# The list scheduler's modelled hop between engines goes from 0.2 to 0.1, and the layer norm's loads of x get a semaphore of their own

### What is the reference?

```python
xn = _layernorm(x, axis=-1)                     # x: (8, 4096, 1024)
x = x + attn(xn) + ffn(xn)
# attn: q, k (short convolution, silu, l2 norm), v, beta, g; per step t and head:
#   Hkk = decay*Hkk + w*k k^T;  Hkv = decay*Hkv + w*k v^T
#   solve (Hkk + lamb) s = q with 15 CG iterations;  o = s Hkv
#   then an rms norm over each head and @ Wo
# ffn: xn @ (W + up_aux @ lora_up @ lora_down @ down_aux)^T + b
```

### What was edited?

The 4 loads of x for the layer norm of each chunk are recorded with `wdma` on slot 7, which nothing else uses, and no longer with `dma`. They and the residual's loads of x list `rSTG` also as read. The scheduler's tie window and its hop between engines, both in modelled us, are read from the environment and are not set there in these runs: the window stays 0.01, and the hop becomes 0.1 where it was 0.2. The order of instructions on any engine of the kernel can follow from that.

```diff
@@ the scheduler's constants
+_SCHED_WIN = float(os.environ.get("SCHED_WIN", "0.01"))
+_SCHED_HOP = float(os.environ.get("SCHED_HOP", "0.1"))
@@ _schedule
-            while h and h[0][0] <= t0 + 0.01:
+            while h and h[0][0] <= t0 + _SCHED_WIN:
...
-            lat = 0.0 if (eng[i] == eng[k] or eng[i] == "d") else 0.2
+            lat = 0.0 if (eng[i] == eng[k] or eng[i] == "d") else _SCHED_HOP
@@ layer norm, for each of 4 tiles of a chunk
-                dma(xs, x_d[t0 + tt * 128:t0 + (tt + 1) * 128, :], writes=(rSTG,))
+                wdma(xs, x_d[t0 + tt * 128:t0 + (tt + 1) * 128, :], 7,
+                     reads=(rSTG,), writes=(rSTG,))
@@ tail, for each of 8 residual pieces of a chunk
                     dma(stg[:, (tt % 2) * CH:(tt % 2 + 1) * CH],
                         x_d[t0 + tt * 128:t0 + (tt + 1) * 128,
-                            mh * 512:(mh + 1) * 512], reads=(), writes=(rSTG,))
+                            mh * 512:(mh + 1) * 512], reads=(rSTG,),
+                        writes=(rSTG,))
```

More of the change, by code:

```diff
@@ L2 @@
 import heapq
+import os
 import numpy as np
```

### What did one profiled run look like?

One profiled execution on the slowest core, in us unless ns is written; L12 is line 12 of the kernel. 1 busy time (PEld: TensorE's weight loads), 2 busy tenths in 40 slices (PEclk: granted clock), 3 DMA queues, 4 the chain that ended last, 5 costly groups with the idle time before them and its releaser, 6 DMA issues.

```text
span 12237.0 us, 170301 instructions; the slowest of 8 cores (12225.1 to 12237.0 us)
## 1 busy us (share of the span) xinstructions
PE 6331.4 (52%) x53936; PEld 2434.3 (20%) x53936; DVE 7427.8 (61%) x12917; ACT 3468.6 (28%) x3730; POOL 1015.2 (8%) x484
## 2 busy tenths in 40 slices
PE   0145555545555555555555455555555555555555
PEld 0012222122221222122221222212222122212222
DVE  3037665576656666476664766566664666647665
ACT  0012332123321333213331233213332133321332
POOL 0000110001100111001110011001110011100110
PEclk9985555555555555655556555565555555565555
DMA  2010000100010000100001000100001000010000
GB/s 76 25 34 6 1 1 25 32 1 1 1 39 18 1 1 1 50 6 1 1 7 48 3 1 1 35 21 1 1 1 46 10 1 1 1 50 4 1 1 25
DMA packets 173488, 177.92 MB, mean 15 GB/s; under 512 B 94470, under 2 KB 102859, under 8 KB 172608
## 3 DMA queue, kind: packets, MB, share of 16 engines
q1 hardware_dynamic: 172608, 167.04, 4.8%
HBM read 139.46 MB, written 27.26 MB: 14 GB/s over the span
## 4 chain that ended last, share of the span: by engine, by line
DVE 40%; PE 27%; ACT 15%; issue 10%; DMA 7%; DVEq 1%; ACTq 0%; SPq 0%
PE pq L396 19%; DVE landb L411 9%; ACT stg L459 8%; PE pq L400 7%; DVE ptl L411 5%; DVE land L429 5%; DVE q1b L411 4%; ACT abcs L463 4%; DVE sqbf L411 3%; DVE rst L411 3%; DVE bsn L424 2%; DVE sqbf L424 2%; PE pq L407 2%; DMA out<-sqbf 2%; DVE khsc L416 1%
## 5 line engine op out<-in xcount | busy, mean ns | idle before, releaser
L463 ACT CAST abcs<-pq 128x1024 bf16<-128x1024 f32 x960 | 971.5, 1012 | 3579.1 <-PE pq L396 3534.9
L467 POOL TENSOR_TENSOR xst<-xst,q1b 128x1024 bf16<-128x1024 bf16 x480 | 1015.0, 2115 | 11125.5 <-DVE q1b L411 11125.5
L411 DVE TENSOR_TENSOR ptl<-abcs,pq 128x1024 bf16<-128x1024 bf16 x480 | 586.4, 1222 | 1611.7 <-PE pq L400 1569.4
L459 ACT ACTIVATE stg<-stg 4x1024 f32<-4x1024 f32 (+1 forms) x992 | 1046.1, 1054 | 1271.5 <-issue 566.3
L396 PE MATMUL pq<-landb,eloc 4*128 4x512 bf16 x1920 | 966.4, 603 | 627.7 <-DVE landb L411 627.7
L396 PE MATMUL pq<-sqbf,indl 128*4 128x512 bf16 x960 | 484.6, 607 | 1441.1 <-DVE sqbf L411 1441.1
L411 DVE TENSOR_TENSOR landb<-land,stg 4x1024 bf16<-4x1024 f32 x480 | 581.9, 1212 | 514.1 <-ACT stg L459 514.1
L459 ACT ACTIVATE stg<-pq 4x1024 f32<-4x1024 f32 x480 | 486.4, 1013 | 1388.9 <-PE pq L396 1370.7
L396 PE MATMUL pq<-epsrow,ones 1*4 1x512 bf16 x1024 | 516.6, 603 | 676.4 <-ACT stg L459 652.4
L396 PE MATMUL pq<-q1b,indl 128*4 128x512 bf16 x1024 | 520.7, 607 | 604.4 <-DVE q1b L411 604.4
L459 ACT ACTIVATE stg<-land 4x1024 f32<-4x1024 f32 x480 | 507.6, 1057 | 684.8 <-DVE landb L411 684.8
(11 more groups left out here) (130 smaller groups left out, 7910.7 us busy)
## 6 DMA issues: line engine op xcount, KB each, us to landing
wmt<-WQKVT_BF SPq DMA_DIRECT2D x192, 256.0 KB, 2.6
stg<-x SPq DMA_DIRECT2D x32, 512.0 KB
wrhs<-WO_BF SPq DMA_DIRECT2D x64, 256.0 KB, 2.6
stg<-x SPq DMA_DIRECT2D x64, 256.0 KB
wrhs<-WEFF_BF SPq DMA_DIRECT2D x64, 256.0 KB, 2.6
out<-sqbf SPq DMA_DIRECT2D x64, 256.0 KB
WQKVT_BF<-stg SPq DMA_DIRECT2D x24, 256.0 KB
stg<-Wq SPq DMA_DIRECT2D x8, 512.0 KB
```

What stands on the lines that cost most here:

```text
L411: return K.op("v", lambda e: e.tensor_tensor(out=out, in0=a, in1=b, op=op), reads, writes, out=out)
L459: return K.op("s", lambda e: e.activation(out=out, in_=in_, func=f, **kw), tuple(reads) + (CONSTS,), writes, out=out)
L463: return K.op("s", lambda e: e.copy(out=out, in_=in_), reads, writes, out=out)
L467: return K.op("p", lambda e: e.tensor_tensor(out=out, in0=a, in1=b, op=op), reads, writes, out=out)
```

### What were the times without the change?

| | us |
|---|---|
| time, median of 2 runs (12233.21 to 12237.66) | 12235.44 |
| the profiled execution's own time | 12238.53 |
| its span on the slowest core (core 3) | 12237.0 |
| spans of all cores | 12225.1 to 12237.0 |
| DVE busy | 7427.8 (61%) |
| PE busy | 6331.4 (52%) |
| ACT busy | 3468.6 (28%) |
| DMA traffic | 177.92 MB, mean 15 GB/s |

### What did the forecast say?

Most of the time was taken to be the CG loop, with VectorE gapless from csc to the next q1b product. 12235 - 7 + 48 gave about 12276 us, lowered to 12262 because the flip was only argued; range 12160 to 12340.

### Faster or slower?

Slower: a run takes 0.62% more time than it did.

| | before | after |
|---|---|---|
| time, median (lowest to highest) | 12235.28 us (12229.82 to 12240.68, 8 runs) | 12311.91 us (12306.19 to 12315.53, 9 runs) |
| ratio to before, 95% interval | | 1.0062 (1.0051 to 1.0073) |
| span, slowest core of the profile | 12237.0 us | 12310.4 us |
| DVE busy | 7427.8 us | 7893.8 us |
| PE busy | 6331.4 us | 6302.0 us |

The kernel became 77 us slower, 0.6%, which is clear of the noise and far under 2%. The lines of the changed kernel lie 3 or 4 further down: its L414 is the tensor product of VectorE that was L411, and its L399 the matmul that was L396.

The account below looks back on a forecast made before the run.

Parts of the forecast that it names:

- The exchange itself: CG loop: with the hop halved, landb becomes ready just after csc, inside the tie window, and goes ahead of q1b<-abcs,pst.
- landb would start some 0.1 us late: CG loop, VectorE behind csc: landb waits for its matmuls on sqbf, 480 x 0.1 = 48 us more.
- the orders of projection and layer norm: Projection and layer norm: their instruction orders may shift too, either way; priced at nothing.
- The semaphore: 7 chunk boundaries: layer norm's first sum stops waiting for the last output store; at most 11 us go, 7 taken.
- The way to the other side: CG loop: q1b<-abcs,pst leaves VectorE's gapless stretch, 288 us less, 11,950 us; chance of faster by over 2% 0.07.

### Why was the prediction right in its direction, and too small in its size?

- **The main cause.** In 464 of the 480 steps of the CG loop (8 chunks of 15 iterations over 4 pairs) two VectorE instructions changed places: landb<-pq,stg, which needs two matmuls on sqbf, now runs right behind the mask product csc, ahead of q1b<-abcs,pst, which needs nothing new. landb is not ready when csc ends and VectorE idles 0.20 us in a string of instructions that had no gap. With the two put back in the changed kernel it took 12194.13 us instead of 12311.91; with the two exchanged in the kernel before, and nothing else, it took 12352.75 us instead of 12235.37. The differences are 118 and 117 us.
- **The exchange itself was forecast, from the scheduler's own arithmetic.** In its formulas a VectorE product of 1024 columns is 0.10 + 1024 x 0.00095 = 1.0728 us and a matmul of 512 columns 0.03 + 512 x 0.0008 = 0.4396 us. Counted from the end of sqbf, csc ends at 1.0728, and landb is ready after two hops and two matmuls: at 1.2792 with a hop of 0.2, and at 1.0792 with 0.1. The difference of 0.0064 lies inside the tie window of 0.01, within which the scheduler takes the instruction with the longer remaining path, and that is landb. The new order has the exchange in 464 of the 480 steps, where the old one had it in none.
- **The step that was mis-sized: "landb would start some 0.1 us late", 48 us.** The prediction let landb start when its matmuls end. On the chip it starts 0.17 to 0.18 us after that (the matmuls end at 1944.96 + 1.01 = 1945.97 and landb starts at 1946.14; the profile models the ends of matmuls, so this part is rough, but not the time between two VectorE starts), so the instruction behind csc starts 1.41 to 1.42 us after csc where it was 1.14: 0.28 us late. Some 0.05 us of it come back further on, where ScalarE's first instruction follows its matmuls 1.16 us after their start and no longer 1.21. The usual step grew from 16.30 to 16.54 us, which for 464 steps is 111 us; by the starts of GpSimd's additions, one in each step, the eight loops together grew by 115 us (7710.9 to 7826.0 between the first and the last addition of each), and 118 were measured.
- **The second mis-sized step: the orders of projection and layer norm, "which I price at nothing".** They gained. With the exchange undone, the hop of 0.1 took 12194.13 us against 12229.36 with a hop of 0.2 and the same semaphores, 35 us less. The starts of GpSimd's additions, one in each step, show where, against the kernel with the new semaphore alone: the first of the kernel comes 15.7 us earlier, the seven stretches from a chunk's last addition to the next chunk's first are together 59.5 us shorter (3313.9 us and not 3373.4), and the eight loops, each from its first addition to its last, take 42.3 us of it back (7710.9 us and not 7668.6), 38 us of them in the loops' first steps, 21.3 us each and not 16.6. That leaves 33 of the 35 us. Which of the new orders there does it was not tried.
- **The semaphore: right, and small.** The forecast was that the first sum of the layer norm no longer waits for the last output store of the chunk before. It waits for its load only: between the first two chunks VectorE idled 4.06 us ahead of it and not 5.25. With the new semaphore alone the kernel took 12229.36 us, 6 us less than before (forecast: 7), but its interval, 0.9987 to 1.0006, does not exclude no change.
- **The sum.** -6 for the semaphore, -35 for the other new orders, and +118 for the exchange make +77 us; 12311.91 - 12235.28 = 76.6 us. The prediction had -7, 0 and +48, and went down to 12262 us because the exchange was only argued. The time lies in its range of 12160 to 12340 us, 50 us above its point, and that is in part luck: two errors have opposite signs. The exchange alone, without the gain that was not forecast, gave 12352.75 us, above the range.
- **The way to the other side did not come.** The prediction's strongest rival was that q1b<-abcs,pst leaves VectorE's string without gaps, for 288 us less. It moved, but to a place between land and the next q1b product, still inside that string.
- **A rival that the trace after offers falls.** The product ptl<-abcs,pst became 0.87 us longer (693 to 1567 ns), and that is most of VectorE's added busy time. With GpSimd's addition cut to 64 columns it fell back to 693 ns, and the time stayed at 12307.06 us: it stands ahead of an instruction that waits for ScalarE in any case.

### What carries over to other kernels?

A list scheduler that breaks ties by the remaining path takes its modelled latencies at their word: where one instruction is ready at once and a more urgent one within the tie window, a hop that is modelled too short puts the urgent one in front and a real wait into a string that had none. Take the two release times from the trace (here 0.15 us from VectorE to TensorE, 1944.81 to 1944.96, and 0.17 back, and 1.01 us for the pair of matmuls where the model has 0.88), and look after each change of a constant at whether the order in the hottest loop changed. An instruction that became 0.87 us longer need not cost anything; the time between two equal instructions of successive steps says what the step costs.

### What did the runs show of the hardware?

A VectorE product of two bf16 operands in SBUF hardly advances while GpSimd's addition of two operands in SBUF runs. In the kernel after the addition starts at 1932.70 and ends at 1934.82; ptl<-abcs,pst starts at 1933.76 in it and takes 1.61 us, to 1935.37, which is 0.55 us after the addition's end, nearly its whole usual 0.69. A step earlier it started at 1917.50, took 1.33 us, and again ended 0.55 us after the addition (1918.28). With an addition of 0.30 us that was over before it started, it took 0.69 us. GpSimd's addition kept its 2.11 us. The Trainium skill, SBUF — State Buffer, section "SBUF: two separate sides", says that VectorE and GpSimd share a pair of ports as an exclusive lock, held by whoever starts first for the whole instruction, and that a VectorE operation with two SBUF inputs needs it when the GpSimd operation reads SBUF; this case's trace agrees, with the 1.61 and 0.69 us. The product q1b<-pst,pq, with one operand from PSUM, started before the addition and ran in its time, and kept its 1.20 us; in the kernel before, the copy land<-pq from PSUM started within an addition (at 1935.85, in 1934.94 to 1937.06) and kept its 1.20 us too.
